# Splitting the weighted sum of a cross-attention loop into two parts around the steps between them

## The chip, the cores and the metric

The kernel runs on one core of a Trainium2 chip. The time is the device time of one execution in microseconds (us). The engines are TensorE (PE; its weight loads are PEld), VectorE (DVE), ScalarE (ACT), GpSimd (POOL) and SyncE (SP, which issues DMAs). Each engine takes its instructions strictly in the order in which they are written; engines wait for each other on semaphores.

## The reference

One decoder layer: self-attention over 16 sequences of 56 tokens (16 heads), cross-attention to 1500 context rows of width 96, and a feed-forward network of eight experts. The part that matters here is the cross-attention, which takes most of the time:

```
k, v = kv[0], kv[1]
atten = softmax(einsum('bhid,bhjd->bhij', q, k) * SCALE, axis=-1)
res = einsum('bhij,bhjd->bhid', atten, v)
out = res.transpose(0, 2, 1, 3).reshape(b, lq, H * DK) @ Wproj + bproj
```

The kernel folds the key and value weights into the query side and the output side, so that for each of 16 sequences (called batches, b) it multiplies 896 query rows (16 heads of 56) with 1500 context rows, takes exp, and multiplies with the context again. Accuracy near float32 comes from splitting operands into a float16 high part and a float16 low part.

## The kernel before

`half(b)` is the main loop of a batch; each engine has its own copy. A batch has 24 **slots**, i = 0 to 23. A slot is one chunk of 125 context rows (c = i // 2) by one half of the query rows (g = i % 2: 512 rows where i is even, 384 where i is odd). For each slot:

- PE makes the **scores**, three products of 512 or 384 columns (L683 to L685), always two slots ahead. `scores(b, i + 2)` waits on `phi_ready` of slot i, since ACT must have read the bank.
- ACT takes the exponential twice, as float32 `prob` (L1115) and as float16 `phi` (L1117).
- DVE takes the difference as the low part `plo` (L1322).
- PE does the **weighing** (`weigh`): four (or three) tiles of 128 query rows, with three products each, L702 (phi with high context), L703 (phi with low context), L704 (plo with high context). So 12 products in an even slot and 9 in an odd one. `weigh` waits for `plo_ready` of its slot (`wait_low`), and its last product raises `pv_done`, on which ACT waits before it overwrites phi.

The softmax needs the maxima of the **next** batch in advance: 21 **maxima** per batch. For each, PE makes one product of 500 columns (`maximum`, L661) into one of two banks (each waits on `mx_done` of the maximum two before), and DVE reduces it (L1308). Their number per slot is written out by hand in `MAXIMA`; the even batches have `[1, 0, 2, 2, 1, 1, 0, 1, 0, 0, 2, 0, 1, 1, 2, 1, 2, 0, 2, 2, 0, 0, 0, 0]`, the odd ones `[0, 0, 0, 0, 1, 1, 1, 2, 2, 2, 1, 2, 0, 1, 1, 1, 1, 1, 2, 2, 0, 0, 0, 0]`. After the 21st, DVE makes `nmax` (L1316), and PE turns it (`turn_maxima`, L669) at the end of slots 20 and 21.

Also spread over the slots are **preparing steps** for later batches: self-attention of the next pair of sequences (xT, qkv, S0, S1, PT0, PT1, PV, aoT, y), its queries (x1T, q0 to q3), context transposes (c0 to c2, L634) and output transposes (o0, o1, L625). The tables `PE_STEPS`, `ACT_STEPS` and `DVE_STEPS` say at which slot; on PE, place "a" is behind the scores and place "b" is behind the weighing. In even batches PE has at place a: c1 (slot 0), o1 (2), qkv (4), S0 (8, L593, which waits for the DVE masks, L1266), PT0 (14, L600), PT1 (15), aoT (19), y (20), c0 (23). In odd batches: o0 (0), o1 (1), x1T (2), q0 (3), q2 (6).

PE's order in a slot is: scores of slot i + 2; the steps of place a; the first maximum, if there is one; the weighing; the second maximum, if there is one; the steps of place b. DVE's order in a slot is: plo of slot i + 1; the maxima of slot i; its steps. ACT's order is: prob and phi of slot i + 2, then its steps.

Of the kernel before, what the change touches and what calls it, by code (L numbers as in the profile page):

```python
# [13 lines left out]
P = 128  # L14
# [3 lines left out]
def decoder_layer(nc, x, ctx_768, W_qkv, b_qkv, W_out, b_out, Wq, Wkv, Wproj, bproj,  # L18
# [13 lines left out]
    L, E = ctx_768.shape[1:]  # L32
# [6 lines left out]
    KP = 125  # L39
    KC = L // KP  # L40
# [3 lines left out]
    HALF_TILES = [4, 3]  # L44
    HW = [P * n for n in HALF_TILES]
    CHUNKS = 2 * KC
# [20 lines left out]
    with ctx:  # L67
# [3 lines left out]
        def sem(name):  # L71
            return ctx.enter_context(nc.semaphore(name))
# [4 lines left out]
        ACC = bank[4:6]  # L77
# [60 lines left out]
        def early(name, shape, dt=F32):  # L138
            return early_space.enter_context(nc.sbuf_tensor(name, shape, dt))
# [29 lines left out]
        cs = [early(f"cs{i}", [P, 2, KC, E + 1], F16) for i in range(3)]  # L169
# [6 lines left out]
        plo = [early(f"plo{i}", [KP, HW[0]], F16) for i in range(3)]  # L176
# [105 lines left out]
        sc_full, prob_ready, phi_ready, plo_ready, pv_done = (sem(n) for n in (  # L282
            "sc_full", "prob_ready", "phi_ready", "plo_ready", "pv_done"))
# [5 lines left out]
        def wait(eng, s, val):  # L289

            if val > 0:
                eng.wait_ge(s, val)
# [64 lines left out]
        def due(steps, b, place):  # L357

            for name, at in steps[b % 2].items():
                if at == place:  # L360
                    if name in ("o0", "o1"):
                        if b > 0:
                            yield name, b - 1
                    elif name in ("c1", "c2"):
                        if b + 1 < B:
                            yield name, b + 1
                    elif b + 2 < B:
                        yield name, b + 2 if name in ("c0", "cs", "cs0", "cs1") else b // 2 + 1


        def wait_low(eng, b, i):

            wait(eng, plo_ready, CHUNKS * b + i + 1)
# [4 lines left out]
        def chunk(i):  # L378

            g = i % 2  # L380
            return i // 2, g, slice(g * HW[0], g * HW[0] + HW[g])
# [191 lines left out]
        def _(pe):  # L573
# [76 lines left out]
            def maximum(b, j):  # L650

                t, k = j // GROUPS, j % GROUPS
                if j < GROUPS:
                    pe.wait_ge(cT_ready, GROUPS * b + k + 1)
                if j == 0:
                    wait(pe, mxT_ready, 2 * b)
                heads = -(-(t + 1) * P // N)
                pe.wait_ge(qhi_ready, QG * (b // 2) + -(-heads // QH))

                wait(pe, mx_done, NMAX * b + j - 1)  # L660
                pe.matmul(mx_bank(b, j)[:, 0:GW], qhi[b // 2 % 2][0:E, b % 2, t * P:(t + 1) * P],  # L661
                          cT[b % 2][0:E, 0, k * GB:(k + 1) * GB, 0:KP], start=True, stop=True).then_inc(mx_full, 1)

            def turn_maxima(b, g):

                pe.wait_ge(nmax_ready, b + 1)
                for a in range(HALF_TILES[g]):
                    t = g * HALF_TILES[0] + a
                    ins = pe.transpose(MX16[g][0:1, a * P:(a + 1) * P], nmax[:, t:t + 1], ident16[:, :])  # L669
                ins.then_inc(mxT_full, 1)  # L670

            def scores(b, i):

                c, g, cols = chunk(i)
                if i < 2:
                    pe.wait_ge(mxT_ready, 2 * b + g + 1)
                    pe.wait_ge(qlo_ready, QG * (b // 2 + 1))

                wait(pe, phi_ready, CHUNKS * b + i - 1)
                hi, lo = cT[b % 2][0:E + 1, 0, c, 0:KP], cT[b % 2][0:E, 1, c, 0:KP]  # L680
                qh, ql = qhi[b // 2 % 2][:, b % 2, cols], qlo[b // 2 % 2][:, b % 2, cols]
                o = SC[i % 2][0:KP, 0:HW[g]]
                pe.matmul(o, hi, qh, start=True, stop=False)  # L683
                pe.matmul(o, hi[0:E, :], ql, start=False, stop=False)  # L684
                pe.matmul(o, lo, qh[0:E, :], start=False, stop=True).then_inc(sc_full, 1)  # L685

            def weigh(b, i):

                c, g, _ = chunk(i)
                if i == 0:  # L690
                    pe.wait_ge(cslo_ready, 2 * (b + 1))
                if c == 0:

                    wait(pe, on_ready, 2 * b + g - 1)
                wait_low(pe, b, i)
                s = b % 3
                hi, lo = cs[s][0:KP, 0, c, 0:E + 1], cs[s][0:KP, 1, c, 0:E]
                for a in range(HALF_TILES[g]):
                    rows = slice(a * P, (a + 1) * P)
                    o = ACC[g][:, a * P:a * P + E + 1]  # L700

                    pe.matmul(o, phi[i % 3][:, rows], hi, start=(c == 0 and a == 0), stop=False, skip_group_check=True)  # L702
                    pe.matmul(o[:, 0:E], phi[i % 3][:, rows], lo, start=False, stop=False, skip_group_check=True)  # L703
                    ins = pe.matmul(o, plo[i % 3][:, rows], hi, start=False, stop=(c == KC - 1),  # L704
                                    skip_group_check=True)
                ins.then_inc(pv_done, 1)

            def half(b):

                last = b == B - 1  # L710
                j = 0

                def prepare(i, place):
                    for name, n in due(PE_STEPS, b, (i, place)):
                        prep(name, n)

                for i in range(CHUNKS):
                    if i + 2 < CHUNKS:
                        scores(b, i + 2)
                    elif not last:  # L720
                        scores(b + 1, i + 2 - CHUNKS)
                    prepare(i, "a")
                    n = 0 if last else MAXIMA[b % 2][i]
                    for m in range(n):
                        if m == 1:
                            weigh(b, i)
                        maximum(b + 1, j)
                        j += 1
                    if n < 2:
                        weigh(b, i)  # L730
                    prepare(i, "b")
                    if i in TURN[b % 2] and not last:
                        turn_maxima(b + 1, TURN[b % 2].index(i))
# [112 lines left out]
            for b in range(B):  # L846
                half(b)
# [24 lines left out]
            for g in range(2):  # L872
                if g == 1:
                    pe.wait_ge(oT_ready, 2 * B)
                for k in range(H):
                    if g == 0 and k == H // 4:
                        prep("o1", B - 1)
                    if g == 1 and k == 4:
                        turn_y(0)
                    ins = pe.matmul(bank[g][:, 0:HALF], U[:, k, :],  # L880
                                    oT[:, g * B // 2:(g + 1) * B // 2, k * N:(k + 1) * N],
                                    start=(k == 0), stop=(k == H - 1))
# [5 lines left out]
            ins = pe.transpose(bank[6][:, P:P + NE * FC], b1r[:, :], ident[0:NE * FC, 0:NE * FC])  # L888
# [17 lines left out]
            for g in range(2):  # L906
                pe.wait_ge(f_dve, NORM3[g])
                for a in range(4):
                    j = 4 * g + a
                    ins = pe.transpose(bank[4 + g][:, a * CAP:(a + 1) * CAP], xf[:, j, :], ident[0:CAP, 0:CAP])  # L910
                done(ins)
            pe.wait_ge(f_dve, GATE_T)
            for g in range(2):
                pe.wait_ge(f_act, XFT + g)
                ins = pe.matmul(bank[6 + g][:, 0:HALF], gateT[:, :, :].rearrange("c e r -> c (e r)"),
                                xfT[:, g * HALF:(g + 1) * HALF], start=True, stop=True)
# [3 lines left out]
            g = EARLY_GROUPS  # L920
            for r in range(ROUNDS):
                pe.wait_ge(f_dve, FLAG[r])
                if r < LAST:
                    done(pe.matmul(bank[0][:, 0:1], block[:, :], flag[:, :], start=(r == 0), stop=True,
                                   skip_group_check=True))
                else:
                    done(pe.matmul(bank[0][:, 1:2], block[:, :], flag[:, :], start=False, stop=True,
                                   skip_group_check=True))
# [7 lines left out]
            for g in range(2):  # L936
                for a in range(4):
                    j = 4 * g + a
                    ins = pe.transpose(bank[3 + g][0:CAP, a * P:(a + 1) * P], vals[:, j * CAP:(j + 1) * CAP],
                                       ident[:, :])  # L940
                done(ins)

            for g, (m, after) in enumerate(((mge, MGE), (mgt, MGT))):
                pe.wait_ge(f_dve, after)
                m16 = bank[5 + g][:, :].bitcast(F16).rearrange("p (j k) -> p j k", k=P)
                for j in range(TT):
                    ins = pe.transpose(m16[0:CAP, j, :], m[:, j * CAP:(j + 1) * CAP], ident16[:, :])
# [6 lines left out]
            for s in range(1, TT):  # L954
                ins = pe.matmul(cum[:, :, s:TT, :], ones16[:, :], sel[:, :, 0:TT - s, :], start=False,
                                stop=(s == TT - 1), skip_group_check=True)
            done(ins)
            for j in range(TT):
                ins = pe.matmul(bank[0][0:CAP, 0:NE], ones16[:, :], sel[:, 0, j, :], start=(j == 0),
                                stop=(j == TT - 1))  # L960
# [6 lines left out]
            for j in range(TT):  # L967
                pe.wait_ge(f_dve, G0 + j)
                gj = G[:, j, :, :].rearrange("p e s -> p (e s)")
                for g in range(2):  # L970
                    for part, w in enumerate((yhi, ylo)):
                        pe.matmul(bank[3 + g][:, 0:HALF], w[:, j, :], gj[:, g * HALF:(g + 1) * HALF],
                                  start=(j == 0 and part == 0), stop=(j == TT - 1 and part == 1))
                if j == 0:
                    pe.wait_ge(identv_ready, 1)
                for h in range(2):
# [3 lines left out]
                    for a in range(NE // 2):  # L980
                        ins = pe.matmul(TURN_BANK[q % 3][0:CAP, a * P:(a + 1) * P], G[:, j, NE // 2 * h + a, :],
                                        identv[:, j, :], start=True, stop=True)
# [620 lines left out]
```

## Time and profile before

| | |
|---|---|
| time, median of 3 runs | 726.29 us (726.09 to 726.33) |
| profiled execution, device time | 726.56 us |
| its span, first to last instruction | 724.8 us |
| mean granted TensorE clock | 0.999 |

The span is read so: up to about 58 us the first batch is prepared, from there to about 626 us the 16 batches run, in pairs of about 73.8 us (an even and an odd one), and the rest is the output product and the experts. In the views, a line such as "131.43 0.38 PE L661" gives start in us from the beginning of the span, duration, engine and source line. PE's matmuls are pipelined: the shown duration is longer than the distance to the next start, so the distance between starts is PE's pace. A bracket at the end of a row is the idle time of the engine before it and what ended it. The third batch (even) has its slot 0 at 124.7 us and its L669 of slot 20 at 158.2 us; the rows of the other pairs repeat these about every 73.8 us.

### The profile page before, as it was taken

How to read it: one execution, taken by the hardware profiler on the slowest of the kernel's cores; microseconds unless marked ns; L12 is line 12 of the kernel's file. 1: busy time of each engine (PE TensorE's matmuls, PEld its weight loads, DVE VectorE, ACT ScalarE, POOL GpSimd, SP SyncE). 2: the span in 40 equal slices, each digit the busy share in tenths (PEclk: the TensorE clock that was granted, in tenths of full speed). 3: DMA queues.
4: the chain of work that ended last, by engine and by line, in shares of the span. 5: the costliest groups of instructions: out<-in, count | busy, mean ns of one | idle time of the engine just before them, and what ended most of it. 6: DMA issues, size and time to landing. Idle time of an engine off the chain costs nothing.

```text
span 724.8 us, 19305 instructions
## 1 busy us (share of the span) xinstructions
PE 700.6 (97%) x7798; PEld 526.5 (73%) x7798; DVE 597.4 (82%) x1288; ACT 530.1 (73%) x1085; POOL 37.4 (5%) x76
## 2 busy tenths in 40 slices
PE   8889999999999999999999999999999999998897
PEld 5647877777777777777777777777777777645676
DVE  5679989998999899979997989798979886328863
ACT  3547888888888888788879887979797879405351
POOL 1000000000000000000000000000020000021100
PEclk9999999999999999999999999999999999999999
DMA  6200180000100000011001100000000000000000
GB/s 165 82 32 2 32 235 34 1 11 25 34 3 3 31 34 3 1 34 34 2 1 34 34 2 1 34 34 1 2 3 2 2 2 2 26 1 0 2 2 27
DMA packets 9196, 18.28 MB, mean 25 GB/s; under 512 B 1259, under 2 KB 4627, under 8 KB 9108
## 3 DMA queue, kind: packets, MB, share of 16 engines
q1 hardware_dynamic: 8180, 16.89, 7.5%
q8 instruction: 63, 1.03, 0.6%
q10 hardware_dynamic: 928, 0.15, 0.2%
q14 instruction: 25, 0.20, 0.1%
HBM read 16.12 MB, written 0.46 MB: 23 GB/s over the span
## 4 chain that ended last, share of the span: by engine, by line
PE 65%; DVE 28%; ACT 3%; issue 2%; POOL 0%; DVEq 0%; ACTq 0%
DVE mx L1308 13%; DVE plo L1322 8%; PE bank L683 8%; PE bank L684 7%; PE bank L685 7%; PE bank L702 5%; PE bank L704 5%; PE bank L703 5%; PE bank L661 5%; PE bank L880 3%; PE bank L610 2%; PE bank L634 2%; PE bank L625 2%; PE bank L775 2%; PE bank L669 1%
## 5 line engine op out<-in xcount | busy, mean ns | idle before, releaser
L1115 ACT ACTIVATE prob<-bank 125x512 f32<-125x512 f32 (+1 forms) x384 | 209.8, 546 | 77.6 <-PE bank L685 74.7
L1322 DVE TENSOR_TENSOR plo<-prob,phi 125x512 f16<-125x512 f32 (+1 forms) x384 | 236.8, 621 | 32.1 <-ACT phi L1117 28.1
L1308 DVE TENSOR_REDUCE mx<-bank 128x1 f32<-128x500 f32 x336 | 217.1, 671 | 2.4 <-PE bank L661 2.1
L1117 ACT ACTIVATE phi<-bank 125x512 f16<-125x512 f32 (+1 forms) x384 | 209.3, 545 | 0.0
L702 PE MATMUL bank<-cs,phi 125*128 125x97 f16 x1344 | 205.5, 207 | 0.9 <-DVE plo L1322 0.9
L704 PE MATMUL bank<-cs,plo 125*128 125x97 f16 x1344 | 204.6, 206 | 0.0
L703 PE MATMUL bank<-cs,phi 125*128 125x96 f16 x1344 | 204.1, 206 | 0.0
L703 PEld LDWEIGHTS bank<-cs,phi 125*128 125x128 f16 x1344 | 130.7, 97 | 30.6
L702 PEld LDWEIGHTS bank<-cs,phi 125*128 125x128 f16 x1344 | 129.9, 97 | 29.0 <-DVE plo L1322 11.7
L683 PE MATMUL bank<-qhi,cT 97*125 97x512 f16 (+1 forms) x384 | 140.4, 366 | 0.7 <-ACT qhi L1041 0.5
L684 PE MATMUL bank<-qlo,cT 96*125 96x512 f16 (+1 forms) x384 | 135.9, 354 | 0.0
L685 PE MATMUL bank<-qhi,cT 96*125 96x512 f16 (+1 forms) x384 | 134.4, 350 | 0.0
L704 PEld LDWEIGHTS bank<-cs,plo 125*128 125x128 f16 x1344 | 130.8, 97 | 0.0
L661 PE MATMUL bank<-cT,qhi 96*128 96x500 f16 x336 | 126.3, 376 | 2.8 <-DVE mx L1308 0.9
L685 PEld LDWEIGHTS bank<-qhi,cT 96*125 96x125 f16 x384 | 52.9, 138 | 20.4
L684 PEld LDWEIGHTS bank<-qlo,cT 96*125 96x125 f16 x384 | 53.0, 138 | 6.1
L683 PEld LDWEIGHTS bank<-qhi,cT 97*125 97x125 f16 x384 | 52.1, 136 | 4.9 <-ACT qhi L1041 0.7
L661 PEld LDWEIGHTS bank<-cT,qhi 96*128 96x128 f16 x336 | 32.3, 96 | 28.0 <-issue 16.5
L1041 ACT ACTIVATE cT<-bank 96x1000 f16<-96x1000 f16 x48 | 48.4, 1009 | 4.5 <-PE bank L634 3.5
L1041 ACT ACTIVATE qhi<-bank 96x448 f16<-96x448 f32 (+1 forms) x64 | 34.5, 540 | 3.5 <-PE bank L669 2.1
L535 POOL TENSOR_SCALAR ve<-mv 128x1 f32<-128x1 f32 x16 | 6.0, 375 | 492.4 <-DVE mv L1232 492.4
L1299 DVE TENSOR_TENSOR qlo<-bank,qhi 96x448 f16<-96x448 f32 x32 | 19.7, 616 | 12.3 <-ACT qhi L1041 12.3
(232 smaller groups left out, 866.3 us busy)
## 6 DMA issues: line engine op xcount, KB each, us to landing
cf<-in_ctx SPq DMA_DIRECT2D x16, 562.5 KB
fc<-in_L_ffn_fc2s SPq DMA_DIRECT2D x1, 2048.0 KB, 19.7
wkv<-in_L_xattn_Wkv SPq DMA_DIRECT2D x2, 384.0 KB, 10.4
wq<-in_L_xattn_Wq SPq DMA_DIRECT2D x1, 512.0 KB, 5.1
wproj<-in_L_xattn_Wproj SPq DMA_DIRECT2D x1, 512.0 KB, 14.9
x1p<-x SPq DMA_DIRECT2D x2, 224.0 KB
out<-res SPq DMA_DIRECT2D x2, 224.0 KB, 2.5
xin<-in_x SPq DMA_DIRECT2D x1, 224.0 KB
```

The lines of the kernel that those rows point to most:

```text
L661: pe.matmul(mx_bank(b, j)[:, 0:GW], qhi[b // 2 % 2][0:E, b % 2, t * P:(t + 1) * P], cT[b % 2][0:E, 0, k * GB:(k + 1) * GB, 0:KP], start=Tr ...
L683: pe.matmul(o, hi, qh, start=True, stop=False)
L684: pe.matmul(o, hi[0:E, :], ql, start=False, stop=False)
L685: pe.matmul(o, lo, qh[0:E, :], start=False, stop=True).then_inc(sc_full, 1)
L702: pe.matmul(o, phi[i % 3][:, rows], hi, start=(c == 0 and a == 0), stop=False, skip_group_check=True)
L703: pe.matmul(o[:, 0:E], phi[i % 3][:, rows], lo, start=False, stop=False, skip_group_check=True)
L704: ins = pe.matmul(o, plo[i % 3][:, rows], hi, start=False, stop=(c == KC - 1), skip_group_check=True)
L1041: return act.activation(o, i, ACT.Copy)
L1115: act.activation(prob[i % 3][:, 0:HW[g]], src, ACT.Exp).then_inc(prob_ready, 1)
L1117: act.activation(phi[i % 3][:, 0:HW[g]], src, ACT.Exp).then_inc(phi_ready, 1)
L1308: dve.tensor_reduce(mx[:, j // GROUPS, j % GROUPS:j % GROUPS + 1], mx_bank(b, j)[:, 0:GW], X, ALU.max).then_inc(mx_done, 1)
L1322: dve.tensor_tensor(plo[i % 3][:, 0:HW[g]], prob[i % 3][:, 0:HW[g]], phi[i % 3][:, 0:HW[g]], ALU.subtract).then_inc(plo_ready, 1)
```

## The change

`weigh` becomes two functions. `weigh_high` has the two products with phi (L702, L703) and waits for `phi_ready`; it stands at once behind the scores, ahead of place a. `weigh_low` has the product with plo (L704), waits for `plo_ready`, raises `pv_done`, and stands where `weigh` stood. The number of products is the same. ACT's and DVE's programs are unchanged.

```diff
-            def weigh(b, i):
+            def weigh_high(b, i):
                 c, g, _ = chunk(i)
                 if i == 0:
                     pe.wait_ge(cslo_ready, 2 * (b + 1))
                 if c == 0:
                     wait(pe, on_ready, 2 * b + g - 1)
-                wait_low(pe, b, i)
+                pe.wait_ge(phi_ready, CHUNKS * b + i + 1)
                 s = b % 3
                 hi, lo = cs[s][0:KP, 0, c, 0:E + 1], cs[s][0:KP, 1, c, 0:E]
                 for a in range(HALF_TILES[g]):
                     rows = slice(a * P, (a + 1) * P)
                     o = ACC[g][:, a * P:a * P + E + 1]
                     pe.matmul(o, phi[i % 3][:, rows], hi, start=(c == 0 and a == 0), stop=False, skip_group_check=True)
                     pe.matmul(o[:, 0:E], phi[i % 3][:, rows], lo, start=False, stop=False, skip_group_check=True)
-                    ins = pe.matmul(o, plo[i % 3][:, rows], hi, start=False, stop=(c == KC - 1),
-                                    skip_group_check=True)
+
+            def weigh_low(b, i):
+                c, g, _ = chunk(i)
+                wait_low(pe, b, i)
+                hi = cs[b % 3][0:KP, 0, c, 0:E + 1]
+                for a in range(HALF_TILES[g]):
+                    rows = slice(a * P, (a + 1) * P)
+                    ins = pe.matmul(ACC[g][:, a * P:a * P + E + 1], plo[i % 3][:, rows], hi, start=False,
+                                    stop=(c == KC - 1), skip_group_check=True)
                 ins.then_inc(pv_done, 1)
...
+                    weigh_high(b, i)
                     prepare(i, "a")
                     n = 0 if last else MAXIMA[b % 2][i]
                     for m in range(n):
                         if m == 1:
-                            weigh(b, i)
+                            weigh_low(b, i)
                         maximum(b + 1, j)
                         j += 1
                     if n < 2:
-                        weigh(b, i)
+                        weigh_low(b, i)
                     prepare(i, "b")
```

## Rows read from the trace of the kernel before

**Rows 1.** The page's first part: busy us, share of the span, instructions.
```profile
PE 700.6 (97%) x7798; PEld 526.5 (73%) x7798; DVE 597.4 (82%) x1288; ACT 530.1 (73%) x1085; POOL 37.4 (5%) x76
```
**Rows 2.** Busy time by stretch: its bounds, length, then each engine (instructions).
```profile
core 0: us, PE busy (x) PEld busy (x) DVE busy (x) ACT busy (x) POOL busy (x), PEclk, DMA share, GB/s
128.60:149.90 21.30, 21.28 (x236) 16.38 (x235) 21.23 (x44) 17.61 (x39) 0.83 (x1) 1.00 0.01 2
...
158.20:172.00 13.80, 13.66 (x177) 10.63 (x176) 9.53 (x22) 12.85 (x27) 1.14 (x2) 1.00 0.14 44
172.00:194.60 22.60, 22.46 (x270) 16.68 (x267) 22.57 (x41) 18.29 (x36) 0.00 (x0) 1.00 0.08 27
```
**Rows 3.** The chain that ended last, odd batch: start, us, what.
```profile
98.24 0.62 DVE qlo L1299
...
120.96 0.38 PE bank L669 x4
```
**Rows 4.** PE in order of time, slots 0 to 5 of an even batch.
```profile
125.35 0.60 PE L634 MATMUL bank<-ident,cs 125*96 125x125 f16 x8
125.79 0.38 PE L661 MATMUL bank<-cT,qhi 96*128 96x500 f16 x1
...
130.82 0.37 PE L661 MATMUL bank<-cT,qhi 96*128 96x500 f16 x1
...
131.43 0.38 PE L661 MATMUL bank<-cT,qhi 96*128 96x500 f16 x1
...
133.12 0.38 PE L661 MATMUL bank<-cT,qhi 96*128 96x500 f16 x1
...
134.36 0.37 PE L661 MATMUL bank<-cT,qhi 96*128 96x500 f16 x1
```
**Rows 5.** DVE in order of time, same slots.
```profile
126.32 0.67 DVE L1308 TENSOR_REDUCE mx<-bank 128x1 f32<-128x500 f32 x1
...
128.41 0.35 DVE L1236 TENSOR_SCALAR xn<-xin,mv,rs 128x128 f32<-128x128 f32 x1 [1.00 <-POOL rs L537]
...
130.01 1.25 DVE L1308 TENSOR_REDUCE mx<-bank 128x1 f32<-128x500 f32 x2
...
133.53 0.68 DVE L1308 TENSOR_REDUCE mx<-bank 128x1 f32<-128x500 f32 x1
...
134.77 0.68 DVE L1308 TENSOR_REDUCE mx<-bank 128x1 f32<-128x500 f32 x1
```
**Rows 6.** DVE in order of time, slots 6 to 20 of that batch.
```profile
137.10 0.87 DVE L1266 TENSOR_SCALAR kb<-kT,groupmask 128x256 f16<-128x256 f16 x4
...
144.77 0.55 DVE L1322 TENSOR_TENSOR plo<-prob,phi 125x384 f16<-125x384 f32 x1
...
150.39 0.56 DVE L1322 TENSOR_TENSOR plo<-prob,phi 125x384 f16<-125x384 f32 x1 [0.47 <-ACT phi L1117]
...
157.97 0.18 DVE L1316 TENSOR_REDUCE nmax<-mx 128x7 f16<-128x21 f32 x1
```
**Rows 7.** PE in order of time, slots 8 to 20 of that batch.
```profile
138.12 0.28 PE L593 MATMUL bank<-kb,qb 128*112 128x224 f16 x1
...
145.10 0.37 PE L661 MATMUL bank<-cT,qhi 96*128 96x500 f16 x1
...
146.44 0.55 PE L600 MATMUL bank<-ident,ep 112*128 112x112 f32 x4
...
157.68 0.20 PE L704 MATMUL bank<-cs,plo 125*128 125x97 f16 x1
...
158.07 0.20 PE L704 MATMUL bank<-cs,plo 125*128 125x97 f16 x1
158.21 0.38 PE L669 MATMUL bank<-ident,nmax 128*1 128x128 f16 x4
```
**Rows 8.** ACT in order of time, slots 13 to 15 of that batch.
```profile
147.03 0.55 ACT L1041 ACTIVATE aT<-bank 128x448 f32<-128x448 f32 x1 [0.28 <-PE bank L600]
...
149.85 0.51 ACT L1117 ACTIVATE phi<-bank 125x384 f16<-125x384 f32 x1
```
**Rows 9.** PE in order of time, last batch, slot 1.
```profile
602.10 0.53 PE L625 MATMUL bank<-ident,on 128*96 128x128 f32 x3 [0.19 <-ACT oT L1041]
```

## The prediction

> **What bounds the kernel now.** The page comes first: PE is busy for 97% of the span, DVE for 82%, ACT for 73% [rows 1]. Read alone, that says that PE is the bound. But it is an average, so I read the busy time by stretch next. In the middle of an even batch, from 128.6 to 149.9 us, DVE is busy for 21.23 of 21.30 us, and in the middle of an odd one, from 172.0 to 194.6, for 22.57 of 22.60; PE is as dense in both. Only behind a turn of the maxima (158.2 to 172.0) has DVE air, 9.53 of 13.80 us [rows 2]. So two engines are saturated side by side for some 50 of each 74 us, and I must ask which one releases the other at the end of a stretch. In the chain of waits the odd batch answers it: from qlo at 98.24 to L669 at 120.96 the chain is all DVE [rows 3]. In the even batch the chain goes along PE, but nmax ends on DVE at 157.97 + 0.18 = 158.15, and PE's L669, which needs it, starts at 158.21 [rows 6, 7]. DVE is 0.06 us away from being the bound there too: any delay of DVE between 128 and 158 us comes out as a delay of the kernel. That is what the reader is to see: a change that spends nothing on PE can still lose on DVE.
>
> **What the change moves.** No product is added. One product of the weighing costs PE (158.07 - 157.68) / 9 = 0.043 us [rows 7] (four tiles of three products; the two L704 rows lie nine products apart). So weigh_high lasts 8 x 0.043 = 0.35 us in an even slot and 6 x 0.043 = 0.26 us in an odd one; weigh_low 0.17 or 0.13. In each slot everything at place a and the first maximum come 0.35 or 0.26 us later than before; weigh_low's end, the second maximum, place b and the next scores come at the same time, if PE does not wait. pv_done is raised by weigh_low, so ACT and DVE get phi, plo and the accumulators no earlier. No DMA is moved, and no queue but PE's.
>
> **Added waits.** phi_ready of slot i costs nothing: scores(b, i + 2), directly ahead, already waits for it. on_ready, for slots 0 and 1, now stands ahead of place a; behind it are queued o0, c1, the first maximum. In the odd batch o0 and o1 wait for it there anyway, and in slot 0 of the even one it is the normalisation of two slots ago. I take nothing, and keep up to 0.1 us per batch.
>
> **Removed waits (the gain).** Where PE waited at place a or at the first maximum or for plo, 0.26 to 0.35 us of products now fill the wait. In the even batch: L593 (S0) starts at 138.12, 0.15 us behind the masks (137.10 + 0.87 = 137.97) [rows 6, 7]; the scores ahead of it would have let it start at about 137.93, so 0.19 us. At L661 of slot 3 about 0.09, and at 145.10 the plo of slot 13 ends at 144.77 + 0.55 = 145.32, so that PE starts the weighing 0.07 us late [rows 4, 6, 7]. In the odd batch about 0.08 at o1; its other waits lie inside the DVE stretch of rows 3 and give nothing, since PE would then only wait longer at L669. Together at most 0.43 us per pair, 3.0 us for seven pairs, if nothing else moved.
>
> **Delayed maxima (the loss), step by step in an even batch.**
> 1. Slot 0: c1 at 125.35 and the first maximum at 125.79 both move by 0.35. It ended at 126.17 and DVE took it at 126.32 [rows 4, 5]; the shortest distance from a maximum's end on PE to DVE's start is 0.04 (133.12 + 0.38 = 133.50, then 133.53 [rows 4, 5]). So it had 0.11 us to spare and DVE starts 0.35 - 0.11 = 0.24 late.
> 2. Behind it on DVE stand the statistics, POOL's rs and xn at 128.41, which DVE was already waiting for (1.00 us idle) [rows 5]; that chain is serial, so it moves by 0.24, and from there DVE is full. The two maxima at 130.01 move by 0.24.
> 3. PE's second maximum of slot 3 (131.43) needs the bank of the second of these. Before, that reduction ended at 130.01 + 1.25 = 131.26 [rows 4, 5]; now at 131.50, and with about 0.14 to 0.15 us from there to PE's start (as at L593 above) L661 can start at 131.65: PE is 0.21 late. (Its first maximum of slot 3, at 130.82, is hidden by weigh_high.)
> 4. Slot 4: the maximum at 133.12 stands behind qkv and now behind weigh_high: 133.12 + 0.21 + 0.35 = 133.68, end 134.06, DVE at 134.10 instead of 133.53: 0.57 late. Slot 5 (134.36, DVE 134.77) likewise has nothing to spare: DVE reaches it at about 135.30, 0.53 late [rows 4, 5].
> 5. DVE is full, so the masks end 0.53 late, at 138.50, and S0 starts at 138.65. Its wait is not gained: what weigh_high covers, the later masks take back. PE is 0.53 - 0.35 = 0.18 late behind it, and about 0.3 behind the plo of slots 9 and 13 (145.32 + 0.53 + 0.1, against 145.38 before) [rows 6, 7].
> 6. Slot 14: PT0 at 146.44 moves by 0.30 + 0.35 = 0.65. ACT was waiting for it (0.28 us idle at 147.03) and then works without a pause to phi at 149.85, for which DVE waits at 150.39 (0.47 idle) [rows 6 to 8]. So this plo is 0.65 late whatever DVE did before. From there DVE is full to nmax but for some 0.11 us: nmax, and with it L669 at 158.21, is about **0.54 us late**.
>
> The least that is left of this, if PE recovers all that it can at S0, is the two maxima without any slack (slots 4 and 5), 0.26 to 0.35 late, less 0.11: about 0.2 us per even batch. The most is step 6 without the 0.11, 0.65.
>
> **The odd batch.** The first maximum of slot 4 and 5 come where DVE has air before 98.24, and x1T, 0.27 late, delays ACT in a stretch where it has air. Slots 6 and 7 have nothing to spare, but there PE is 0.3 us ahead, since its waits at slots 4 and 5 are filled. I take 0, from -0.1 to +0.35 us.
>
> **The sum.** Batch 0 has no wait of PE at slot 3, and batch 14 has no preparing steps of self-attention; I estimate 0.3 and 0.2 us for them. The others give 6 x 0.54 = 3.24. The last batch gains: o1 at 602.10 waited 0.19 us for ACT [rows 9], and the final weighing can do its high part while it waits for the last plo; together -0.35. The sum is 3.24 + 0.3 + 0.2 - 0.35 = +3.4 us. Span 724.8 + 3.4 = 728.2; the median of the runs lies 726.29 - 724.8 = 1.5 us above the span, so **729.7 us**.
>
> **The rivals.**
> - *PE's gaps are filled (faster).* If the later maxima and PT0 fall into slack of DVE and ACT, PE keeps its 0.43 us per pair, and the last batch 0.35: 726.3 - 3.0 - 0.35 = 722.9; half of it 724.6. For it: PE's 97% [rows 1], and steps at place a that have been hidden in all slots but a few. Against it: DVE's 21.23 of 21.30 us and 0.06 us ahead of L669 [rows 2, 6, 7]. It decides if DVE can be 0.2 us late at slot 5 without nmax being late. Chance 0.13. The Trainium skill, "Perfetto Trace Analysis", Optimization Strategy, advises the same way, to find the gaps on the most-contended engine within a regime and let what blocks them start sooner or finish sooner; by it PE's gaps are the target. [...]
> - *Both cancel (same).* The least loss, 0.2 x 7 = 1.4, less the last batch 0.35, gives +1.0: 727.3; with the gain at S0 kept in part, 726.3. For it: the 0.47 us of idle at 150.39, which absorbs what DVE alone is late. Against it: step 6 reaches that row through ACT. Chance 0.17.
> - *More is lost (slower still).* If PE isn't ahead in slots 6 and 7 of the odd batch, its DVE chain starts 0.35 late: 7 x 0.35 = 2.4 more, 732.1. Chance 0.15.
> - *Forecast.* Slower by 2 to 5 us, around 729.7. Chance 0.55.
>
> **How the numbers follow.** Slower by over 0.2% (1.45 us, about what a measurement of this kernel tells from no change) is the forecast and the last rival: 0.70. Same is 0.17, faster 0.13. The range leaves out most of the faster case and little above: 725.5 to 732.2. The forecast's own range, from 0.3 to 0.65 per even batch, is 728 to 731.
>
> **What would show it.** In the profile after: POOL's release of xn about 0.24 us later within its batch; DVE's idle time at the maxima of slots 4 and 5; S0 directly behind the masks, now with weigh_high ahead; aT still waiting for PT0, with a longer idle time; the wait of L669 for nmax in the even batch, which was nothing, at about 0.2 us; even batches about 0.5 us longer, odd ones the same. If instead PE's starts stay in place and L669 doesn't wait, the loss doesn't exist and the first rival holds. The prediction is also wrong if a product costs more when it isn't followed by one with the same accumulator, or if odd batches become longer.

## The result, and the profile after

| | before | after |
|---|---|---|
| median | 726.31 us (4 runs) | 731.62 us (731.46 to 731.80, 4 runs) |
| ratio | | 1.0073, 95% interval 1.0061 to 1.0085 |
| span of the profiled execution | 724.8 us | 730.1 us |

The change makes the kernel 5.3 us slower; 3.4 were forecast. The time lies in the wide range (725.5 to 732.2) and outside the forecast's own (728 to 731). First the page of after, to be held against [rows 1].

```profile
PE 704.8 (97%) x7798; PEld 536.0 (73%) x7798; DVE 597.0 (82%) x1288; ACT 530.2 (73%) x1085; POOL 37.3 (5%) x76
```

It tells nothing of the cause: DVE and ACT work as long as before. The stretch of the even batch that was full on DVE ([rows 2], 21.23 of 21.30 us) tells more. It stands about 0.9 us later in this execution:

```profile
129.50:150.80 21.30, 21.22 (x235) 16.58 (x234) 20.81 (x44) 17.09 (x37) 0.89 (x2) 1.00 0.01 2
```

DVE has 0.4 us of new idle time there. Where the time went is read best from nmax to nmax, since each batch makes it once. In the order of time of DVE, the three that bound an odd and an even batch:

```profile
85.09 0.18 DVE L1323 TENSOR_REDUCE nmax<-mx 128x7 f16<-128x21 f32 x1
...
121.68 0.18 DVE L1323 TENSOR_REDUCE nmax<-mx 128x7 f16<-128x21 f32 x1
...
159.63 0.18 DVE L1323 TENSOR_REDUCE nmax<-mx 128x7 f16<-128x21 f32 x1
```

The even batch lasts 159.63 - 121.68 = 37.95 us. Before, the two starts were 120.73 and 157.97 [rows 6], so 37.24 (37.25 in most batches): +0.70. The odd batch lasts 36.59 instead of 36.49: +0.09. Over all 16 nmax starts of both traces the batches give 0.47 (batch 0) + 6 x 0.70 + 7 x 0.09 + 0.10 (batch 14) = +5.4; from the last nmax to the end of the span after is 0.5 shorter. The rest of the span's 5.3 us, 0.4, lies ahead of the first nmax, where nothing was changed; in before it is at 46.62 us, in after at 47.01, and in the executions profiled below anywhere from 46.2 to 46.8. I take it for scatter of the start; a cause was not sought.

Inside the even batch, DVE of after, in order of time (subtract 0.95, the difference of the nmax ahead, to hold it against [rows 5] and [rows 6]):

```profile
127.51 0.68 DVE L1315 TENSOR_REDUCE mx<-bank 128x1 f32<-128x500 f32 x1
...
129.60 0.35 DVE L1243 TENSOR_SCALAR xn<-xin,mv,rs 128x128 f32<-128x128 f32 x1 [1.00 <-POOL rs L537]
...
135.06 0.68 DVE L1315 TENSOR_REDUCE mx<-bank 128x1 f32<-128x500 f32 x1 [0.32 <-PE bank L661]
...
136.26 0.67 DVE L1315 TENSOR_REDUCE mx<-bank 128x1 f32<-128x500 f32 x1
...
138.58 0.86 DVE L1273 TENSOR_SCALAR kb<-kT,groupmask 128x256 f16<-128x256 f16 x4
...
151.97 0.56 DVE L1329 TENSOR_TENSOR plo<-prob,phi 125x384 f16<-125x384 f32 x1 [0.53 <-ACT phi L1124]
```

The maximum of slot 0 is 127.51 - 0.95 - 126.32 = 0.24 late, xn too; that of slot 4 is 0.58 late and now has idle time ahead of it that PE's L661 ends, where it had none; that of slot 5 0.54, the masks 0.53, the plo behind the idle time 0.63. These are the steps of the prediction, one after the other. The bracket at 135.06 is the line to look for in such a case: an engine that never waited for PE now does.

PE and ACT of after around slots 14 to 16, each in order of time:

```profile
148.00 0.56 PE L600 MATMUL bank<-ident,ep 112*128 112x112 f32 x4
...
151.92 0.38 PE L661 MATMUL bank<-cT,qhi 96*128 96x500 f16 x1
152.47 1.80 PE L610 MATMUL bank<-v,aT 128*56 128x18 f32 x32 [0.17 <-issue]
```
```profile
148.60 0.54 ACT L1048 ACTIVATE aT<-bank 128x448 f32<-128x448 f32 x1 [0.54 <-PE bank L600]
...
151.79 0.58 ACT L1048 ACTIVATE aT<-bank 128x448 f32<-128x448 f32 x1
```

PT0 (L600) is 148.00 - 0.95 - 146.44 = 0.61 late, and ACT's idle time ahead of the first aT has grown from 0.28 [rows 8] to 0.54. But there is one thing that the prediction has not: PV (L610) starts 0.55 us behind the maximum ahead of it, 0.10 behind the end of the second aT (151.79 + 0.58 = 152.37). In the trace of before the same two starts are 0.31 apart (the view ends inside the 32 products of PV):

```profile
150.68 0.38 PE L661 MATMUL bank<-cT,qhi 96*128 96x500 f16 x1
150.99 1.67 PE L610 MATMUL bank<-v,aT 128*56 128x18 f32 x29
```

So PE waits there for 0.24 us more. Where that lands is seen on DVE in slot 18, at the plo of slot 19 and the two maxima behind it, first in before and then in after:

```profile
154.38 0.56 DVE L1322 TENSOR_TENSOR plo<-prob,phi 125x384 f16<-125x384 f32 x1
154.86 1.31 DVE L1308 TENSOR_REDUCE mx<-bank 128x1 f32<-128x500 f32 x2
```
```profile
155.87 0.56 DVE L1329 TENSOR_TENSOR plo<-prob,phi 125x384 f16<-125x384 f32 x1
156.56 1.26 DVE L1315 TENSOR_REDUCE mx<-bank 128x1 f32<-128x500 f32 x2
```

The plo is 0.54 late, the maximum 0.75. Before, the two starts were 0.48 apart, now 0.69: DVE waits 0.21 us for PE, too little for the view to put a bracket there. PE is 0.51 late at the scores of that slot, and weigh_high of slot 18 itself adds 0.35; 0.11 of that was to spare.

And at the end of the batch, in order of time on PE, the last maximum of slot 19, the low products of slot 20 and the turn:

```profile
157.99 0.38 PE L661 MATMUL bank<-cT,qhi 96*128 96x500 f16 x1
...
159.49 0.34 PE L710 MATMUL bank<-cs,plo 125*128 125x97 f16 x4
159.86 0.38 PE L669 MATMUL bank<-ident,nmax 128*1 128x128 f16 x4
```

L669 starts 0.05 behind nmax's end (159.63 + 0.18 = 159.81) and 0.23 behind the start of the last product (159.49 + 0.34 - 0.20 = 159.63): DVE is the one that releases it. Before, it started 0.06 behind nmax's end and 0.14 behind the start of the last product [rows 6, 7]; e4 below shows that L669 starts 0.13 behind that product where it has no nmax to wait for. So the two engines arrived together, and the 0.06 us of the prediction were no distance at all.

### The profile page after: what moved, and what is told of

Read it like the earlier page. It is cut to its first block, busy times and chain, and to the rows that moved or that the text cites. A ratio compares the mean times of both kernels' runs of the same rounds, so it can differ in the third digit from the quotient of the medians.

```text
span 730.1 us, 19305 instructions
## 1 busy us (share of the span) xinstructions
PE 704.8 (97%) x7798; PEld 536.0 (73%) x7798; DVE 597.0 (82%) x1288; ACT 530.2 (73%) x1085; POOL 37.3 (5%) x76
## 4 chain that ended last, share of the span: by engine, by line
PE 71%; DVE 25%; issue 2%; ACT 1%; POOL 0%; DVEq 0%; ACTq 0%
DVE mx L1315 12%; PE bank L683 8%; PE bank L684 7%; PE bank L685 7%; DVE plo L1329 6%; PE bank L661 6%; PE bank L700 6%; PE bank L710 6%; PE bank L701 6%; PE bank L887 3%; PE bank L634 2%; PE bank L610 2%; PE bank L782 2%; PE bank L625 2%; PE bank L669 1%
## 5 line engine op out<-in xcount | busy, mean ns | idle before, releaser
L700 PE MATMUL bank<-cs,phi 125*128 125x97 f16 x1344 | 163.2, 207 | 0.0
L701 PE MATMUL bank<-cs,phi 125*128 125x96 f16 x1344 | 162.1, 205 | 0.0
L701 PEld LDWEIGHTS bank<-cs,phi 125*128 125x128 f16 x1344 | 121.2, 97 | 35.4
L700 PEld LDWEIGHTS bank<-cs,phi 125*128 125x128 f16 x1344 | 123.6, 96 | 21.0
L661 PE MATMUL bank<-cT,qhi 96*128 96x500 f16 x336 | 125.9, 377 | 2.6 <-DVE mx L1315 0.9
L710 PE MATMUL bank<-cs,plo 125*128 125x97 f16 x1344 | 121.8, 207 | 0.5 <-DVE plo L1329 0.3
L710 PEld LDWEIGHTS bank<-cs,plo 125*128 125x128 f16 x1344 | 92.0, 97 | 28.0 <-DVE plo L1329 3.9
L661 PEld LDWEIGHTS bank<-cT,qhi 96*128 96x128 f16 x336 | 32.7, 97 | 12.9 <-issue 11.0
L634 PE MATMUL bank<-ident,cs 125*96 125x125 f16 x384 | 29.1, 219 | 0.4 <-ACT cT L1048 0.4
```

The costliest lines, as they stand in the source:

```text
L710: ins = pe.matmul(ACC[g][:, a * P:a * P + E + 1], plo[i % 3][:, rows], hi, start=False, stop=(c == KC - 1), skip_group_check=True)
```

## The experiments

All versions but e9 and e10 come from the changed kernel with one switch: a list of slots in which weigh_high stands at once behind the scores. In all others it stands directly ahead of weigh_low, where the whole weighing stood.

```diff
-                    weigh_high(b, i)
+                    early = i in (LAST_HIGH if last else EARLY[b % 2])
+                    if early:
+                        weigh_high(b, i)
                     prepare(i, "a")
                     n = 0 if last else MAXIMA[b % 2][i]
                     for m in range(n):
                         if m == 1:
+                            if not early:
+                                weigh_high(b, i)
                             weigh_low(b, i)
                         maximum(b + 1, j)
                         j += 1
                     if n < 2:
+                        if not early:
+                            weigh_high(b, i)
                         weigh_low(b, i)
```

The results side by side; the intervals from nmax to nmax are those of batches 1 and 2 in each profiled execution:

| version | slots with early high products (even / odd / last batch) | median us | odd, even batch us |
|---|---|---|---|
| before | | 726.4 | 36.50, 37.24 |
| after | all / all / all | 731.62 | 36.59, 37.95 |
| e1 | none / none / none | 725.70 | 36.49, 37.17 |
| e2 | all / none / none | 731.27 | 36.49, 37.95 |
| e3 | none / all / all | 726.17 | 36.58, 37.17 |
| e4 | all but 0, 4, 5, 14, 18 / all / all | 726.15 | 36.66, 37.06 |
| e5 | 0 / none / none | 727.33 | 36.49, 37.40 |
| e6 | 4, 5 / none / none | 727.73 | 36.51, 37.49 |
| e7 | 14 / none / none | 727.72 | 36.50, 37.42 |
| e8 | 3, 8, 13 / 1 / all | 723.93 | 36.49, 36.96 |
| e11 | all but 14 / all / all | 729.79 | 36.57, 37.72 |

**e1: split, but nothing moved (EARLY = (), ()).**

> The products are split into high and low, but the high ones stand directly ahead of the low ones, where the whole weighing stood; so nothing at place a and no maximum moves. Theory (the loss comes from what is delayed by 0.26 to 0.35 us): as before the change or a little faster, 725.3 to 726.3, since the high products cover the few waits for plo (0.07 us per even batch, up to 0.3 in the last batch). Rival (splitting itself costs, because products no longer follow one with the same accumulator or the same weights order): 5 us slower, about 731.

Measured: 725.70 us, ratio 0.9986 (0.9978 to 0.9995). The split itself costs nothing that can be seen, and neither does the new order of the products. The filled waits for plo are worth 0.07 us per even batch (120.54 to 157.71):

```profile
120.54 0.18 DVE L1332 TENSOR_REDUCE nmax<-mx 128x7 f16<-128x21 f32 x1
...
157.71 0.18 DVE L1332 TENSOR_REDUCE nmax<-mx 128x7 f16<-128x21 f32 x1
```

So the whole loss lies in what is delayed.

**e2: the even batches alone.**

> High products at once behind the scores in even batches alone, elsewhere as in e1. Theory: nearly all of the loss is here, 0.47 in batch 0, 0.70 in six batches, 0.1 in batch 14: 726.3 + 4.8 = 731.1, without the gain of the last batch. Rival (each batch pays alike, 5.3 / 15 = 0.35 us): 726.3 + 2.8 = 729.1.

Measured: 731.27 us, ratio 1.0060 (1.0048 to 1.0073). The even batch is as long as in the changed kernel. The loss is where the theory has it.

**e3: the odd batches and the last one alone.**

> High products at once behind the scores in odd batches alone (the last one included). Theory: 7 x 0.08 slower, 0.4 faster in the last batch: 726.5. Rival (each batch pays alike): 726.3 + 7 x 0.35 - 0.4 = 728.4.

Measured: 726.17 us, ratio 0.9993 (0.9984 to 1.0001). Each odd batch is 0.09 longer, 0.6 us in all. From the last nmax to the end e3 is 0.3 us shorter than e1; the filled waits of the even batches, which e1 has too, make up for the rest.

**e4: without the tight slots.**

> The changed kernel, but in the even batches slots 0, 4, 5, 14 and 18 keep their high products behind place a and the first maximum: those where the maximum had under 0.15 us to spare, and the slot of PT0. Theory: the loss of the even batches vanishes and PE's waits at slots 3, 8 and 13 are filled (0.2 to 0.35 us each batch): 726.3 - 7 x 0.25 + 0.6 - 0.4 = 724.7, from 724 to 726. Rival (the loss is spread over all slots by their number, 19 of 24 left): 726.3 + 5.3 x 19 / 24 = 730.5.

Measured: 726.15 us, ratio 0.9993 (0.9985 to 1.0002). Five of 24 slots carry all of the even batch's loss: it goes from 37.95 to 37.06, 0.2 under the batch of before. But the total is 1.5 us above what was expected: the odd batches are 0.17 over before instead of 0.09, batch 14 is 0.2 longer, and the others gain about 0.2 each instead of 0.25. The trace shows where the odd batches get half of their 0.17. PE and DVE of e4 at the end of the same even batch, in order of time:

```profile
157.75 0.34 PE L710 MATMUL bank<-cs,plo 125*128 125x97 f16 x4
158.02 0.38 PE L669 MATMUL bank<-ident,nmax 128*1 128x128 f16 x4
```
```profile
157.70 0.18 DVE L1332 TENSOR_REDUCE nmax<-mx 128x7 f16<-128x21 f32 x1
```

L669 starts 0.14 behind nmax's end and 0.13 behind the start of the last product: here PE is the later one. nmax comes 0.19 earlier in its batch than before, L669 only 0.10, and the odd batch, counted from nmax, gets the 0.09 that PE did not gain. The other 0.08 are those of the changed kernel.

**e5 to e7: one cause each.**

> Like e1 (725.7 us, 37.17 us per even batch from nmax to nmax), but slot 0 of the even batches has its high products at once behind the scores. By the steps of the prediction the first maximum is late by 0.24 us on DVE, and PE, which needs its bank, at slot 3; of this 0.1 to 0.24 reaches nmax: 725.7 + 7 x 0.15 = 726.7. Rival (only slots without any slack matter, POOL's idle second absorbs it): 725.7.

Measured: 727.33 us, ratio 1.0012 (1.0003 to 1.0021); the even batch is 37.40, 0.23 over e1. The 0.24 us that DVE loses at its first maximum reach nmax whole, where I expected a part. DVE's 1.00 us of idle ahead of xn, in which it waits for POOL, is no cover: it is the length of a serial chain that starts behind that maximum.

> Like e1, but slots 4 and 5 of the even batches have their high products at once behind the scores: the two maxima for which DVE has no time to spare. By the steps DVE is 0.3 late at the masks, PE behind S0 too unless it recovers, and nmax 0.2 to 0.3: 725.7 + 7 x 0.25 = 727.5. Rival (PE's wait of 0.19 at S0 and DVE's idle 0.47 us before slot 16 absorb it): 725.7 to 726.2.

Measured: 727.73 us, ratio 1.0018 (1.0009 to 1.0027); 37.49, 0.32 over e1. The masks are 0.32 late, PE, which waits for them at S0, is 0.32 late from there on, and so the 0.47 us of idle ahead of slot 16's plo moves along and absorbs nothing.

> Like e1, but slot 14 of the even batches alone has its high products at once behind the scores, so that PT0 comes 0.35 us later. Theory: ACT, which waits for PT0 and then has no pause, is 0.35 late with phi of slot 17 and with the second aT, so that DVE and PE (at PV, L610, which waits for that aT) are both late: nmax by 0.24 to 0.35, 725.7 + 7 x 0.3 = 727.8. Rival (ACT was idle for 0.28 us there, so PT0 may come later at no cost): 725.7.

Measured: 727.72 us, ratio 1.0017 (1.0008 to 1.0027); 37.42, 0.25 over e1. PE, ACT and DVE of e7, each in order of time:

```profile
150.78 0.38 PE L661 MATMUL bank<-cT,qhi 96*128 96x500 f16 x1
151.36 1.80 PE L610 MATMUL bank<-v,aT 128*56 128x18 f32 x32 [0.20 <-issue]
```
```profile
147.49 0.54 ACT L1057 ACTIVATE aT<-bank 128x448 f32<-128x448 f32 x1 [0.58 <-PE bank L600]
...
150.68 0.58 ACT L1057 ACTIVATE aT<-bank 128x448 f32<-128x448 f32 x1
```
```profile
154.76 0.56 DVE L1338 TENSOR_TENSOR plo<-prob,phi 125x384 f16<-125x384 f32 x1
155.23 1.28 DVE L1324 TENSOR_REDUCE mx<-bank 128x1 f32<-128x500 f32 x2
```

PV starts 0.58 us behind the maximum instead of 0.31, and 0.10 behind the end of the second aT (151.26). Nothing but PT0 and the maximum behind it was delayed in this batch: 0.35 us on a transposition come back as 0.27 of idle PE two slots later, through the two aT copies on ACT. But PV's wait is not the only route to nmax here. DVE, which ACT held up ahead of slot 16's maxima, starts the plo of slot 19 (154.76) 0.28 later in its batch than in e1, and its next maximum 0.47 behind that, without a wait for PE. PE is 0.25 late at the same place. Both routes give the 0.25 of nmax, and e7 does not tell them apart.

**e11: the changed kernel without the delay of PT0.**

> The changed kernel (731.6 us, 37.95 us per even batch), but slot 14 of the even batches keeps its high products behind PT0 and the first maximum. Theory (what the prediction missed is PV, L610, which waits for the second aT, late because ACT got PT0 0.65 late): PT0 is only 0.3 late, PV doesn't wait, the maximum of slot 18 is 0.24 less late, nmax 0.2: 37.74 us per even batch, 731.6 - 7 x 0.2 = 730.2. Rival (slot 14 counts for no more than the prediction's step 6, or PV isn't on the path): if nothing depends on it 731.6; if all of step 6 does, 731.6 - 7 x 0.35 = 729.2.

Measured: 729.79 us, ratio 1.0044 (1.0029 to 1.0059); 37.72 per even batch (37.74 was expected). PE, in order of time:

```profile
151.02 0.38 PE L661 MATMUL bank<-cT,qhi 96*128 96x500 f16 x1
151.32 1.83 PE L610 MATMUL bank<-v,aT 128*56 128x18 f32 x32
```

The two starts are 0.30 apart again. DVE of e11 at slot 18, in order of time (subtract 0.06, the difference of the nmax ahead, to hold it against before):

```profile
154.73 0.56 DVE L1338 TENSOR_TENSOR plo<-prob,phi 125x384 f16<-125x384 f32 x1
155.44 1.26 DVE L1324 TENSOR_REDUCE mx<-bank 128x1 f32<-128x500 f32 x2 [0.16 <-PE bank L661]
```

The plo is 0.29 late, the maximum 0.52, and the bracket names PE. So 0.23 us of the even batch hang on PT0, and without it the rest still reaches nmax through the maximum of slot 18, which the prediction did not look at. e11 takes away both routes from PT0, the late plo and the late PV; that PV's is the one that sets nmax in the changed kernel is read from DVE's wait for PE at slot 18, and no run separates the two. The three causes alone add up, 0.23 + 0.32 + 0.25 = 0.80, to the 0.78 by which the changed kernel's even batch exceeds that of e1. Slot 18 was not run by itself.

**e9, e10: is DVE the bound?** These leave PE's order as it was before the change and add one DVE instruction in seven even batches:

```diff
+                    if b % 2 == 0 and b < B - 2 and i == 9:      # e10: 18
+                        dve.memset(spare[:, :], 0.0)
```

> The kernel before, with one more small DVE instruction (a memset of a spare 128x128 tile, some 0.1 to 0.2 us) at the end of slot 9 of the seven even batches with preparing steps. It leaves out nothing. Theory (DVE is full from slot 1 to slot 15 and all but the bound): a part of it reaches the time, but only the part that the 0.47 us of idle before slot 16 doesn't absorb, since ACT and PE aren't touched: PE is delayed through the plo of slots 9 and 13, PT0 with it. From 0.05 to 0.15 us per batch, 726.4 + 0.7 = 727.1. Rival (PE alone is the bound): 726.4.

> The same extra DVE instruction at the end of slot 18 of the same batches, between the idle time before slot 16 and nmax. Theory (nmax on DVE is 0.06 us ahead of L669): nearly its whole duration reaches the time in every even batch, 726.4 + 7 x 0.12 = 727.2. Rival (PE alone is the bound, nmax is awaited by nobody): 726.4.

Measured: 727.42 us, ratio 1.0011 (1.0002 to 1.0021), and 727.34 us, ratio 1.0011 (1.0001 to 1.0020). DVE of e9 and of e10, in order of time:

```profile
140.30 0.17 DVE L1355 MEMSET spare<- 128x128 f32 x1
140.39 0.56 DVE L1273 TENSOR_REDUCE amax<-bank 112x8 f32<-112x448 f32 x1
```
```profile
155.96 0.17 DVE L1355 MEMSET spare<- 128x128 f32 x1
156.04 0.63 DVE L1323 TENSOR_TENSOR plo<-prob,phi 125x512 f16<-125x512 f32 x1
```

The instruction takes 0.08 to 0.09 us of DVE's order, and the even batch becomes 0.07 longer in both (37.31), 0.5 us in seven batches. In both profiled executions one and the same odd batch (11) is 0.35 longer as well: in e9 DVE's x1Tlo starts there 0.45 us behind the end of the copy on ACT that it waits for, in batch 9 of the same execution 0.10. Why is not known. The two together are 0.85 of the 0.95 and 0.87 us that the medians lie above before, so the batch, not the median, is what answers the question. An 0.09 us memset on an engine that the page shows 82% busy comes out at about four fifths of its length, in both places. PE, at 97%, isn't the bound by itself.

**e8: early only where PE waited.**

> High products at once behind the scores only where the trace of before shows PE waiting at place a or at the first maximum and where no maximum is tight: slots 3, 8 and 13 of the even batches, slot 1 of the odd ones, and the whole last batch. Theory: per even batch 0.08 + 0.19 us of waits filled, of which DVE's own chain to nmax lets 0.1 to 0.2 through; last batch 0.4: 725.7 - 7 x 0.15 - 0.3 = 724.3, faster than both kernels. Rival (DVE alone sets the time of the even batch, so PE's waits are worth nothing): 725.7 - 0.3 = 725.4.

Measured: 723.93 us, ratio 0.9966 (0.9952 to 0.9979). It is 2.5 us faster than before, of which 0.7 are those of e1, and 7.7 faster than the changed kernel; the even batch takes 36.96, 0.21 under e1 and 0.28 under before. The same move, made in four slots of 48 and in the last batch, wins.

## Why the prediction was right, and where it was short

- **Sign and place: right; size: short.** Slower, by the even batches; e2 and e3 show both. But the even batch's 0.70 lies above the forecast's most, 0.65, and 731.62 above its 731.
- **The 0.06 us ahead of L669** were read as DVE's distance from being the bound. There was none: 0.05 to 0.06 stand there wherever DVE releases L669. PE's wait for nmax there, forecast at 0.2 us, is 0.10 (0.23 less 0.13). The conclusion, that any delay of DVE comes out, holds all the more (e9, e10).
- **Steps 1 to 5: right in size.** Maximum of slot 0 late by 0.24 (0.24 forecast), slot 4 0.58 (0.57), slot 5 0.54 (0.53), masks 0.53 (0.53). S0 starts at 139.59 us on PE, 0.15 behind the masks' end (138.58 + 0.86), so its wait was indeed taken back. e5 and e6 show that each of the two causes counts alone.
- **Step 6 was the one that was mis-sized: 0.54 us forecast, 0.70 measured.** It followed PT0 through ACT to phi and plo, and took PE to stay 0.3 late. On that route it was right: the plo ahead of slot 18's maxima is 0.54 late. It left out that the same stretch of ACT without a pause also delays the second aT, for which PV waits on PE, and that weigh_high of slot 18 delays a maximum there that had 0.11 to spare. PE lost 0.24 at PV and was 0.51 late, so that this maximum was 0.51 + 0.35 - 0.11 = 0.75 late (156.56 - 0.95 - 154.86) and nmax with it. With PE only 0.29 late, as at the maximum ahead of PV, the same sum is 0.53, no more than the forecast. e11 shows that PT0's delay is worth 0.23; that it acts through PV is read from the trace of after, not shown by a run. Six batches by 0.16 us are 1.0 us of the 1.9 that were missing. The row was there to be read: in the trace of before PV stood only 0.19 behind the end of the second aT (150.22 + 0.58 on ACT).
- **Odd batches: 0 forecast, 0.09 measured, 0.6 us in all.** The prediction named longer odd batches as a sign of being wrong, and they are longer. The expected lead of PE of 0.3 us was smaller by 0.1, because q1 waits for the bank that DVE's qlo of q0 reads, and q0 had been delayed too. In after, DVE in order of time (first fence) and PE (second):

```profile
171.20 0.62 DVE L1306 TENSOR_TENSOR qlo<-bank,qhi 96x448 f16<-96x448 f32 x1 [0.56 <-ACT qhi L1048]
...
176.06 0.68 DVE L1315 TENSOR_REDUCE mx<-bank 128x1 f32<-128x500 f32 x1 [0.21 <-PE bank L661]
```
```profile
171.87 0.25 PE L642 MATMUL bank<-x1Thi,Mhi 128*96 128x112 f16 x1
```

  q1 (171.87) starts 0.05 behind qlo's end (171.82), and the maximum of slot 6 then keeps DVE waiting for 0.21 us, where it had no wait.
- **Batch 0: 0.3 forecast, 0.47 measured; batch 14: 0.2 against 0.1; last batch: -0.35 against about -0.5.** Estimates, the first two without a working; all of the right sign. The scatter of the start gives the remaining 0.4 of the profiled span.
- **The rival that more is lost** has the time that came nearest, 732.1 against 731.62, and this is luck: its mechanism, odd batches 0.35 longer each, was to bring 2.4 us and brought 0.6.
- **The rival of filled gaps** fails for the change as a whole, and holds for e8. The Trainium skill ("Perfetto Trace Analysis", Optimization Strategy) advises to find the gaps on the most-contended engine and to see what blocks them. That PE is meant here was the prediction's reading of its 97%; in the stretch of rows 2 DVE is as full. e8 fills PE's gaps and gains 0.34%; the change fills the same gaps, forecast at 0.43 us per pair, and loses 0.73%, since it moves 44 other slots as well, some without slack. The rule holds here where each step that is moved has been held against the slack of the engine that takes its result.
- **The rival of both cancelling** fails: the 0.47 us of idle ahead of slot 16's plo absorbed nothing, since the delay reached that row through ACT, as said against it, and in e5 and e6 through PE's wait for the masks at S0.

## What to carry to other kernels

Moving work ahead of a step on a full engine costs nothing on that engine, and up to its own length on every engine that takes the step's result. Before such a move, list for each step that it delays the distance from its end to the start of its consumer less the smallest such distance in the trace (0.04 us here), follow **all** consumers up to where they meet again, and move only past steps whose distance is longer than the work that is moved. A step that feeds a copy chain (PT0 to aT to PV) must be followed to its last reader, not to the first. And once one engine is relieved the other binds soon: in e4 the gain of nmax was 0.19 us and PE let 0.10 of it through.

## What the runs showed of the hardware

- Products of 97 or 96 columns whose weights are 128 columns of float16 keep a pace of 0.043 us in any order: phi, phi, plo as before, or eight with phi and then four with plo (159.49 0.34 x4 above: 0.34 - 0.20 us for three steps); e1, in which that order differs and nothing is delayed, is no slower. The Trainium skill ("TensorE: Matmul & The Clock Gate", Back-to-back issue gap) gives about 81 ns per matmul for a stream of load and matmul pairs of 128 columns; this trace has little more than half of that, though at 97 columns of moving data, and for these products the measurement decides.
- A DVE instruction that the profile shows with 0.17 us takes 0.08 to 0.09 us of the engine's order, as the next one starts before its shown end (e9, e10).
